# Who squares the attention weights: GpSimd alone, or GpSimd and VectorE

**Trace summary.** One profiled execution on the slowest core, in us unless ns is written; L12 is line 12 of the kernel. 1 busy time (PEld: TensorE's weight loads), 2 busy tenths in 40 slices (PEclk: granted clock), 3 DMA queues, 4 the chain that ended last, 5 costly groups with the idle time before them and its releaser, 6 DMA issues.

```text
span 1825.4 us, 24820 instructions
## 1 busy us (share of the span) xinstructions
PE 1600.4 (88%) x8662; PEld 607.3 (33%) x8662; DVE 1685.2 (92%) x2157; ACT 945.7 (52%) x1088; POOL 950.7 (52%) x303
## 2 busy tenths in 40 slices
PE   7999998999996889889888987898878886998887
PEld 3444443444443223213222232232222322433333
DVE  5888888999996999999999999999999998899996
ACT  0000029999996334343343433434434334999995
POOL 0101010211113999797897997978979885121120
PEclk9999999999997999999989989899899998899999
DMA  9777778888883112122111121112211214466762
GB/s 384 266 287 276 279 278 304 357 333 335 316 332 135 70 71 93 51 90 70 70 68 72 70 71 70 71 70 70 71 70 71 92 51 180 186 271 248 279 251 76
DMA packets 43864, 310.32 MB, mean 170 GB/s; under 512 B 4993, under 2 KB 4994, under 8 KB 6658
## 3 DMA queue, kind: packets, MB, share of 16 engines
q1 hardware_dynamic: 39026, 273.91, 40.4%
q10 hardware_dynamic: 4752, 35.13, 4.7%
HBM read 273.37 MB, written 35.65 MB: 169 GB/s over the span
## 4 chain that ended last, share of the span: by engine, by line
DVE 30%; issue 23%; PE 23%; POOL 14%; ACT 7%; DMA 1%; ACTq 0%; DVEq 0%; POOLq 0%; SPq 0%
POOL work L342 14%; PE ps L391 14%; DVE work L1218 13%; PE ps L625 4%; DVE work L1223 3%; DVE ring L1254 2%; DVE ring L1261 2%; ACT work L699 2%; DVE work L1120 1%; DMA ring<-in_adjT_dram 1%; DVE work L1262 1%; DVE work L1125 1%; ACT work L693 1%; ACT work L899 1%; ACT work L703 1%
## 5 line engine op out<-in xcount | busy, mean ns | idle before, releaser
L342 POOL TENSOR_TENSOR work<-work,ring 128x1536 f32<-128x1536 f32 (+1 forms) x256 | 828.4, 3262 | 124.5 <-DVE work L1218 124.5
L1218 DVE SCALAR_TENSOR_TENSOR work<-ps,wn,ring 128x512 f32<-128x512 f32 x1024 | 683.2, 737 | 17.0 <-PE ps L584 17.0
L858 ACT ACTIVATE work<-work 128x512 f32<-128x512 f32 x256 | 161.4, 630 | 428.1 <-DVE work L1218 428.1
L584 PE MATMUL ps<-work,gat 128*32 128x512 f32 x1536 | 294.4, 610 | 78.5 <-POOL work L342 77.2
L569 PE MATMUL ps<-work,en 128*32 128x512 f32 x1536 | 303.5, 620 | 66.4 <-DVE work L1218 38.5
L569 PE MATMUL ps<-work,we 128*32 128x512 f32 x512 | 274.4, 618 | 0.0
L577 PE MATMUL ps<-work,en 128*32 128x512 f32 x512 | 272.3, 614 | 0.0
L574 PE MATMUL ps<-ring,en 128*32 128x512 f32 x512 | 272.3, 614 | 0.0
L576 PE MATMUL ps<-work,gat 128*32 128x512 f32 x512 | 272.3, 614 | 0.0
L584 PE MATMUL ps<-work,wp 128*32 128x512 f32 x512 | 270.0, 610 | 0.0
L625 PE MATMUL ps<-work,xt 128*128 128x512 f32 x512 | 230.0, 604 | 27.3 <-ACT work L901 25.5
(11 more groups left out here) (176 smaller groups left out, 2691.7 us busy)
## 6 DMA issues: line engine op xcount, KB each, us to landing
ring<-in_adjT_dram SPq DMA_DIRECT2D x160, 1024.0 KB, 5.0
ring<-in_adj_dram SPq DMA_DIRECT2D x64, 1024.0 KB, 4.8
s_kept<-work ACTq DMA_DIRECT2D x32, 1024.0 KB, 5.6
work<-s_kept SPq DMA_DIRECT2D x32, 1024.0 KB, 4.8
out_dram<-stage SPq DMA_DIRECT2D x8, 256.0 KB, 5.4
xt<-in_x_T_dram ACTq DMA_DIRECT2D x1, 1536.0 KB, 8.2
xa<-in_x_nat_dram SPq DMA_DIRECT2D x1, 1024.0 KB, 13.3
wp<-in_wpack_dram SPq DMA_DIRECT2D x1, 704.0 KB, 15.9
```

The costliest lines, as they stand in the source:

```text
L342: nc.gpsimd.tensor_tensor(tau2[:, nt % NTAU, 0:k, :], tau[:, nt % NTAU, 0:k, :], a.unsqueeze(1).broadcast_to([P, k, CH]), ALU.mult).then_i ...
L584: last = mm(bank[4][h * FO:(h + 1) * FO, :], g, tau2[:, slot, h, :], **flags)
L858: fn(tau2[:, slot, MASKED, :], tau[:, slot, MASKED, :], ACT.Square).then_inc(l2_c_sq, 1)
L1218: v.scalar_tensor_tensor(out=tau[:, nt % NTAU, h, :], in0=bank[h], scalar=wn[:, nt, h:h + 1], in1=a, op0=ALU.is_lt if h == MASKED else ALU ...
```

**Old kernel.**

| what | value |
|---|---|
| time, median of 3 runs | 1827.14 us (1826.94 to 1827.65) |
| span of the profiled execution | 1825.4 us, 24820 instructions |
| VectorE (DVE) busy | 1685.2 us, 92% |
| TensorE (PE) busy | 1600.4 us, 88% |
| GpSimd (POOL) busy | 950.7 us, 52% |
| ScalarE (ACT) busy | 945.7 us, 52% |
| chain that ended last, largest shares | DVE 30%, issue 23%, PE 23%, POOL 14% |

**Computes.**

```python
C = alpha_src[None, :, :] + alpha_dst[:, None, :]
adj_t = adj_matrix.T[..., None]
tau = adj_t * jnp.exp(jnp.maximum(0.2 * C, C))
tau_sum = jnp.sum(tau, axis=1, keepdims=True)
att_weights = tau / tau_sum
z = jnp.einsum('mnh,nhf->mhf', adj_t * att_weights, h_prime)
return z.reshape(n, heads * f_out) + bias
...
x = _layernorm(x + _L2_gnn_ref(x, adj, ...), axis=-1)
```

**Modification.** VectorE's instruction for head 2 goes, with its semaphore and TensorE's wait on it, and GpSimd's instruction covers heads 0 to 2 in all tiles.

```diff
-def vector_squares(nt):
-
-    return nt % 8 in (1, 4, 6)
...
             def square(c, first=False):
                 for nt in range(NT):
-                    k = 2 if vector_squares(nt) else 3
+                    k = MASKED
                     pool.wait_ge(l2_tau, (c * NT + (nt + 1)) * HEADS)
...
                     pe.wait_ge(l2_sq_g, c * NT + (nt + 1))
-                    if vector_squares(nt):
-                        pe.wait_ge(l2_sq_v, c * vector_squared(NT - 1) + vector_squared(nt))
                     for h in range(HEADS):
...
                             .then_inc(l2_tau, 1)
-                    if vector_squares(nt):
-                        dve.wait_ge(l2_tau, (c * NT + nt) * HEADS + 2)
-                        v.tensor_tensor(tau2[:, nt % NTAU, 2, :], tau[:, nt % NTAU, 2, :], a, ALU.mult)\
-                            .then_inc(l2_sq_v, 1)
                     if tail and nt == 2:
```

More of the change, by code:

```diff
@@ L40 @@
 PER_L0, PER_L1, PER_L2, PER_L3 = 23, 21, 15, 18
-def vector_squares(nt):
-    return nt % 8 in (1, 4, 6)
-def vector_squared(nt):
-    return sum(vector_squares(i) for i in range(nt + 1))
 class Order:
@@ L189, in gnn_layers_kernel @@
                     "transposed", "xT_staged", "xT_kept", "x_kept", "g_products", "exps", "g_kept"))
-        l2_d, l2_vnext, l2_v, l2_tau, l2_sq_v, l2_sq_g, l2_mult, l2_acc_taken, l2_tail_tr, l2_var, l2_seed, l2_rstd, \
+        l2_d, l2_vnext, l2_v, l2_tau, l2_sq_g, l2_mult, l2_acc_taken, l2_tail_tr, l2_var, l2_seed, l2_rstd, \
             l2_norm, l2_tr, l2_xt, l2_x_kept, l2_h_ps, l2_h = (sem("l2_" + n) for n in (
-                "d_spread", "v_next", "v_live", "tau", "squared_vector", "squared_pool", "tile_multiplied",
+                "d_spread", "v_next", "v_live", "tau", "squared_pool", "tile_multiplied",
                 "acc_taken", "tail_transposed", "variance", "rstd_seed", "rstd", "normed", "transposed",
```

**Estimate beforehand.** The prediction took GpSimd and VectorE as bounds in turn, then GpSimd alone after the change. Squares of +66 us and idle time of -92 us gave about -26 us: 1801 us, between 1784 and 1826.

**Effect.** Slower: a run takes 0.61% more time than it did.

The kernel takes 1838.68 us (median of 4 runs, 1834.1 to 1840.23) against 1827.04 us before: 11.6 us slower, a ratio of 1.0061 with a 95% interval of 1.0047 to 1.0076. The profiled execution, with a span of 1832.3 us against 1825.4 us, is the shortest of the four; its difference is 6.9 us. TensorE's mean granted clock was 0.962 of full speed in it and 0.960 before, so the clock does not make the difference.

What follows compares the result with a forecast made beforehand.

Steps and rivals of the forecast that it cites:

- 92 us going: In the attention layer, GpSimd's idle time behind VectorE's tau was to shrink by 124.5 - 32 = 92 us.
- What GpSimd gets: In the attention layer, GpSimd takes over 96 one-head squares: 96 times (3.513 - 2.827) is 66 us more.
- VectorE is relieved and runs ahead: In the attention layer, VectorE loses about 178 us of squares, makes tau in 2.73 us and fills the four-buffer ring.
- The idle time that stays: At VectorE's finishing steps once a chunk, GpSimd keeps 4 us of idle time, 32 us in all.
- the 124.5 us that could shrink: GpSimd's whole idle time behind VectorE's tau in the attention layer before the change, of which 32 us was to stay.
- the prediction's own sum: For the whole change: +66 us of squares and -92 us of idle time, about -26 us.
- The other side: In the attention layer, no running ahead, all GpSimd idle time stays, 66 us on top: 1893 us; slower by over 0.2%: 0.13.

**Why the prediction was wrong.**

**The main cause.** GpSimd's squares grew by 58.2 us in all, and its idle time shrank by only 50.8 us, where the prediction had 92 us going. What stays are long waits of GpSimd behind the steps with which VectorE finishes the previous chunk. These steps read two operands from SBUF and wait for GpSimd; tau then comes late, and GpSimd runs dry. Six of them took 55.4 us in seven chunks before and 144.7 us after, when GpSimd's squares ran back to back. When all of those steps read one operand from PSUM instead of SBUF, the changed kernel fell from 1838.7 to 1776.8 us (61.9 us), and the kernel before from 1826.8 to 1794.0 us (32.8 us). The waits of the finishing steps thus cost about 29 us more after the change (25 us by the ratios); without them the moved squares gain 14 to 17 us. The difference of the two is the measured 11.6 us. It has to be, since all come from the same four times, so it is no separate check.

**What GpSimd gets.** The prediction had GpSimd's squares grow by 66 us, 96 times the difference of a three-head and a two-head square (3.513 - 2.827 us). Measured, the busy time went from 828.4 to 886.6 us: 58.2 us. The durations by themselves did grow by 66 us (256 squares of 3.518 us in the mean against 3.262 us). But instructions that follow without a pause overlap a little at their ends in the profile, and the busy time counts that once. Right in kind, 8 us too much.

**VectorE is relieved and runs ahead.** Right. After the change VectorE often waits for a free buffer (50.6 us against 17.0 us in the profile before), and GpSimd waits 21 times for tau instead of 109 times. With the removal alone, nobody making head 2 in those tiles, the kernel took 1750.3 us.

**The idle time that stays.** This is the step that failed. The prediction let 32 us of GpSimd's idle time stay, 4 us a chunk; measured, 73.7 us stay. Of these, 8.3 us are the wait before the layer's first square, which the prediction counted among the 124.5 us that could shrink. The other 65.4 us are 20 waits of about 3.3 us in seven chunks. Most of them could be read in the profile before: behind VectorE's finishing steps GpSimd waited 5.0 and 3.3 us in each of seven chunks, 58.2 us in all. The rest, 94 short waits, came to 58.0 us, and only these went. The estimate of 4 us a chunk is near the length of one VectorE step, the addition of 3.734 us; it did not price how long GpSimd waits behind the whole group of steps. Had the 8.3 and 58.2 us been left standing, the prediction's own sum would have been +66 - 58 = +8 us. With 92 us forecast to go and 50.8 us gone, its -26 us becomes +7 us in the profiled execution.

**Steps that were short before.** The scaling of the low part, a product of two tiles of 128 x 512 elements in SBUF, shows how a short step can grow. It took 0.68 us in each of seven chunks before, always in a pause of GpSimd of about 0.57 us: in one, a square ended at about 1179.2 us, the scaling began at 1179.50 us, and the next square only at 1179.74 us. After the change those pauses are gone. In six chunks the scaling took about 7.9 us, and a gap of 3.27 us in GpSimd followed; in the seventh it took 1.15 us, and there is no gap. The loss of the pauses is only part of the reason. When GpSimd got its third head while VectorE kept its squares, GpSimd did not pause either, and the scaling took 1.29 to 1.35 us in every chunk.

**The other side.** The prediction priced a way to 1893 us, with a chance of 13% for a slower kernel: VectorE cannot run ahead, its finishing steps meet a GpSimd that is never free, and all 124.5 us of idle time stay. The middle part is what acted. The first did not hold, since VectorE ran ahead, and 73.7 us stayed, not 124.5 us. The measured 11.6 us lie between the forecast and that price.

**A test of the step.** When GpSimd was made to hold its square of tile 1 until the scaling was through, the kernel took 1827.4 us, 11.3 us less than after the change, for a stop of 0.80 us a chunk in the trace. The scaling fell to 1.151 us and the gap behind it went in every chunk. But the addition of the bias rose from 2.514 to 4.389 us and the gap behind that grew, so that in the profile GpSimd's idle time fell by 3.9 us only. The test shows that the gap hangs on the scaling's wait; it also shows that removing one wait lengthens another.

**Not additive.** GpSimd's third head alone cost 52.1 us and the removal of VectorE's squares alone gained 76.4 us; together they should gain 24.3 us and lost 11.6 us. Adding the two was in effect the prediction's method. What it misses is that the waits of the finishing steps depend on both at once: the scaling took 1.305 us with the addition alone, 5.009 us with the removal alone and 6.977 us with both.

**What stays open.** Why the scaling is passed over at the ends of two squares is not shown. It came 0.60 us before the end of a square both at 1063.84 us, where it took 7.93 us, and in the last chunk, at 1425.93 us, where it took 1.15 us. The additions of the bias and of the residual in the same chunks get in at the end of the square under way.

**What to carry to other kernels.**

Work moved from VectorE to GpSimd is paid for in every VectorE step that reads two operands from SBUF, also in those that the change does not touch. List them all. A step that is short today may be short only because GpSimd pauses beside it; here such a step took 1.3 us when it was served at the end of a square and 7.9 us when it was passed over, so an estimate needs a range. Then look at how long GpSimd waits behind these steps in the profile before: a split of the work removes the short waits between tiles (58.0 us here) and not the long ones behind the finishing steps (58.2 us before, 65.4 us after). In the changed kernel the waits of these steps were worth 62 us, against 14 to 17 us for the split. The runs that show this leave out the products and additions of those steps; what a kernel gains that keeps them and has an operand in PSUM was not measured.

**What the runs showed of the hardware.**

- A VectorE step that waits for GpSimd is not always served when the instruction under way ends. The scaling of the low part (128 x 512) that began at 1063.84 us in the kernel after was passed over at the ends of two squares, at about 1064.4 and 1067.8 us, and ran when GpSimd had nothing left, at 1071.2 us. So it went in six of seven chunks, with 7.92 to 8.04 us for 0.68 us of work; in the seventh it took 1.15 us. The Trainium skill, page "SBUF — State Buffer", section "Summary: rules for kernel authors", has the second to issue block until the first finishes; this trace differs in those six chunks, since the step outlasts the square under way and two more.
- A step with one operand in SBUF can wait too: with the others on PSUM, the multiply-and-add of four elements per partition (L984) took between 0.169 and 6.370 us. The Trainium skill, page "SBUF — State Buffer", section "Who interferes with whom", counts this operation (tensor_scalar) among those that can contend with GpSimd, and the trace agrees.
- GpSimd's squares wait as well: two heads took 2.415 us in the mean without VectorE's squares beside them and 2.827 us with them. With three heads a square took about 3.46 us when undisturbed, and 3.9 us where a waiting VectorE step got its turn at the square's start (at 977.9 and 981.8 us in the kernel after).
